# A decoder block in float32: the first feed-forward products of both blocks from rounded parts

## The chip, the cores and the metric

One core of a Trainium2 chip. The time is the device time of one execution in microseconds; the kernel before was run three times: 1431.43 us median, 1429.8 to 1434.38. The engines are TensorE (PE, with its weight loads as PEld), VectorE (DVE), ScalarE (ACT), GpSimd (POOL) and SyncE (SP, which only issues DMAs here). PSUM has eight banks of 128 x 512 float32.

## The reference, cut to what matters

Sixteen batches of 256 tokens with 256 features pass through three stages in a row; everything is float32.

```python
# A: self-attention, 16 heads, then a feed-forward with ReLU
xn = rms_norm(layernorm(x));  q, k, v = xn @ Wq, xn @ Wk, xn @ Wv        # q, k normalised by head
y = softmax(causal(q k + bias)) v @ Wo + x
z = rms_norm(y);  x1 = relu(z @ W1) @ W2 + y                            # W1 is 256 x 1024
# B and D: cross-attention to ctx, 8 heads, then a feed-forward with ReLU
q = layer_norm(layer_norm(x1) + attention(x1, ctx) @ Wo)
f = relu(q @ ffn_w1 + b1) @ ffn_w2 + b2                                 # ffn_w1 is 256 x 1024
# C and the end: nearest of 8 centroids per token, then that expert's gated feed-forward
```

The two products of the change are `z @ W1` and `q @ ffn_w1`.

## The kernel before, in words

The batches run through a software pipeline of five stages, P (load and statistics of x), A (self-attention and its feed-forward), B (cross-attention), D (the feed-forward of the second block) and C (norms and the nearest centroid). One turn works at stage P of a batch, A of the one before, B, D and C of those before that, so up to five batches are in flight. `PHASES` lists the turns: 0 "P", 1 "PA", 2 "PAB", 3 "PABD", then twelve alike "PABDC" (4 to 15, a hardware loop), 16 "ABDC", 17 "BDC", 18 "DC", 19 "C". So A runs in turns 1 to 16, D in 3 to 18. After the last turn the tokens are sorted by expert and 39 tiles of expert work follow (some 240 us); the change doesn't touch them.

Every engine has its own program, written out in order in a function `turn(it)`; all five are in order, and they meet only at semaphores. The work on PE is cut into jobs (A.xn, B.k, D.h0 ...). A job takes one PSUM bank. `BANK_OF` gives its bank; `claim` makes PE wait until all earlier jobs of that bank were read, `full` makes a reader wait for the job, and the reader's last instruction counts up `bank_free` (`e_sem`). Two entries matter below, both for bank 2, one after the other: `("D.q", 2)` and `("B.k", 2)` (line 93).

Order of a full turn on PE: transposes A.xn, B.ctx, D.q; A.qk0 and A.qk1 (8 records of 512 columns); B.k; transposes B.x; A.v; B.q_; D.h0; the rough scores B.m0 to B.m3; B.v; B.m4, B.m5; D.h1; B.m6, B.m7; D.h2; transposes A.q and A.k; D.h3; B.max; then `PLAN`, an order written out by hand of scores, weighed sums and eighths of D.out; then A.wo, B.wo, A.z (transposes of the block's sum), the four A.h, and A.out.

`cols_out` (line 1384) makes one D.h or A.h: 128 hidden rows by 256 tokens twice, each summed over two chunks of 128 features, four products of 128x128 weights by 256 columns. D.h reads `b_zT` (ACT's copy of D.q) and `w11`; A.h reads `a_xnT` (ACT's copy of A.z) and `w01`. ACT evacuates both hidden results with a ReLU.

At the head of a turn DVE does, in this order: `c_xs` (two instructions, line 1031, after POOL's `c_norms`), two reductions of A's squares (line 1091, each after ACT's square of A.qk), the low part of B.k (line 1056, after ACT's high part b_kh), the inverse lengths of A's heads (lines 1074 to 1085, with the low part of B.q_ between), a_hat, and the maxima of the rough scores (line 1114). ACT at the head: copies of A.xn, B.ctx, D.q; square of A.qk0; scaling of C's rows (after `c_xs`); square of A.qk1; two more scalings; b_kh. POOL at the end of a turn: a_rz (after ACT's sums a_ms, which follow A.z's copy), x_keep, the norms b_norm2, a_norms, c_norm, c_norms, b_norm, the last of which DVE needs for `b_xl` (line 994), the last instructions of its turn.

Stage B already uses rounded parts: b_kh, b_qh hold the values rounded to float32r, b_kl, b_ql the rests, and `scores_b` sums three products of them in strips of 32 rows.

Of the kernel before, what the change touches and what calls it, by code (L numbers as in the profile page):

```python
# [31 lines left out]
P = 128  # L32
# [13 lines left out]
SHARED = 22980  # L46
# [80 lines left out]

PHASES = [(0, 1, "P"), (1, 1, "PA"), (2, 1, "PAB"), (3, 1, "PABD"), (4, B - 4, "PABDC"), (B, 1, "ABDC"),
# [35 lines left out]
def _build(nc, d, ctx):  # L164
# [24 lines left out]
    rows_skip = nc.dram_tensor("rows_skip", (B * S, D), F32, kind="Internal")  # L189

# [49 lines left out]

    shared = sbuf(ctx, "shared", [P, SHARED])

    def carver():

        at = [0]

        def carve(name, shape, dt=F32):
            n = int(np.prod(shape[1:]))
            words = n if dt not in (F16, BF16) else n // 2
            at[0] += words  # L250
            assert at[0] <= SHARED, f"{name} finds no room"
            view = shared[0:shape[0], at[0] - words:at[0]]
# [98 lines left out]
    a_mv = sbuf(pa, "a_mv", [P, T, 2])
    a_sc = sbuf(pa, "a_sc", [P, 8, T])
    a_ss = sbuf(pa, "a_ss", [P, T, 2 * H0])
    a_rn = sbuf(pa, "a_rn", [P, T, 2 * H0])
# [3 lines left out]
    a_ms = sbuf(pa, "a_ms", [P, T])  # L358
    a_rz = sbuf(pa, "a_rz", [P, 2, T])
    flat_h = a_hT[:].rearrange("p j s -> p (j s)")  # L360
    onehot = flat_h[0:BUCKETS, 0:S]
    relb = sbuf(pa, "relb", [BUCKETS, H0])
# [10 lines left out]
        "a_p_used": H0 // GROUP, "a_rec": 3 * C, "a_ms": T, "a_rz": 2, "a_xy": 1,  # L373

        "b_loaded": 16, "b_stats": T, "b_mv": T, "b_norm": 2, "x1_kept": 1, "x1_kept2": 1, "b_xl": T, "b_hi": 2,
        "b_p_used": H1 // GROUP, "b_rec": 3 * C, "b_stats2": T, "b_mv2": T, "b_norm2": 2, "b_q": T, "b_qb2": 2,
# [89 lines left out]
    pa.close()  # L466
    up = sbuf(ctx, "up", [P, E, C, 2 * EH])
# [129 lines left out]
    def _(act):  # L597
# [20 lines left out]

        def evacuate(it, job, dst, view=None):

            src = full(act, it, job)[:]
            copy(dst, src if view is None else view(src)).then_inc(e_sem(job), 1)  # L622

        def turn(it):
# [10 lines left out]

            if A:
# [70 lines left out]
            if Bb:  # L707
                if Dd:
                    after(act, "x1_kept2", dd)
                copy(x1_keep[:], x1[:]).then_inc(sig["x1_kept"], 1)  # L710
            for what, st, n in PLAN:
# [9 lines left out]
                for head in n if what == "score" else ():  # L721
# [5 lines left out]
                    else:  # L727
# [220 lines left out]
    def _(dve):  # L948
# [33 lines left out]

        def stats(x, st, mv, s_stats, s_mv, batch):
# [41 lines left out]
        def turn(it):  # L1025
# [125 lines left out]
            if Bb:  # L1151
# [4 lines left out]
                taken(dve, it, "B.wo")  # L1156
                stats(b_q, b_st, b_mv2, "b_stats2", "b_mv2", b)
# [175 lines left out]
    def _(pe):  # L1333
# [58 lines left out]

        def scores_a(it, heads):
# [53 lines left out]
        def turn(it):  # L1447
# [75 lines left out]
            if Dd:  # L1523
                cols_out(it, "D.h3", b_zT, w11, 6)
# [67 lines left out]
            if A:  # L1592
                taken(pe, it, "A.z")
# [3 lines left out]
                for n in range(4):  # L1597
                    cols_out(it, f"A.h{n}", a_xnT, w01, 2 * n)
# [141 lines left out]
```

## Time and profile before

| | |
|---|---|
| median of 3 runs | 1431.43 us |
| profiled execution, its own time | 1430.63 us |
| its span | 1428.8 us |
| PE busy | 1275.9 us, 89% |
| weight loads busy | 929.8 us, 65% |
| DVE busy | 766.8 us, 54% |
| ACT busy | 583.0 us, 41% |
| POOL busy | 390.7 us, 27% |
| mean granted clock of TensorE | 0.961 |

Busy shares are means over the whole span, the expert work at the end among it. A matmul's recorded duration contains its way through the array, so what one costs in a row of them is the distance of their starts. In the timeline's rows `x8` means eight instructions of one kind that follow each other; the bracket is idle time of that engine ahead of the first one, and what ended it. Lines L622, L659, L1337 and L1372 are helpers' lines (a copy, a rounding copy, every product, every transpose), so a row is told apart by its tiles and its place. Many of stage B's, C's and D's tiles lie in one buffer and are all called `shared`.

### The profile page before, as it was taken

The page shows a single profiled execution, that of the slowest core. Times are in us where ns is not written, and L with a number is a line of the kernel's source. Part 1 is how long each engine was busy: PE and PEld are TensorE (multiplying, and loading weights), DVE is VectorE, ACT ScalarE, POOL GpSimd, SP SyncE. Part 2 cuts the span into 40 slices and gives each one's busy share as a digit, 9 for nine tenths or more (in the row PEclk, how much of TensorE's full clock was granted, in tenths as well). Part 3 has the DMA queues.
Part 4 walks back from the last instruction along what each step waited for, and adds up shares of the span by engine and source line. Part 5 has one row for each costly group of instructions (what it writes and reads, how often), then busy time and mean ns, then how long its engine had stood idle before and what let it go on. Part 6 is the DMA issues. An engine that isn't in the chain of part 4 may idle for free.

```text
span 1428.8 us, 27261 instructions
## 1 busy us (share of the span) xinstructions
PE 1275.9 (89%) x8838; PEld 929.8 (65%) x8839; DVE 766.8 (54%) x2053; ACT 583.0 (41%) x1253; POOL 390.7 (27%) x680
## 2 busy tenths in 40 slices
PE   6588999999999999999999999999987449999997
PEld 4365776767777776767777777767765325555554
DVE  5645566676766666676666666676643241121111
ACT  3424436363545536363544536363522212222221
POOL 2311121212141221213141221213122124444443
PEclk9598999999999999999999999999999669999999
DMA  8300000000000000000000000000054002112111
GB/s 273 97 8 9 16 1 31 1 29 0 29 29 0 29 0 29 0 29 0 29 29 0 29 0 29 0 29 22 2 192 177 30 22 62 53 56 60 59 55 38
DMA packets 44135, 56.69 MB, mean 40 GB/s; under 512 B 6486, under 2 KB 38016, under 8 KB 44097
## 3 DMA queue, kind: packets, MB, share of 16 engines
q1 hardware_dynamic: 37824, 41.23, 8.8%
q0 software_dynamic: 5616, 14.43, 3.5%
q10 hardware_dynamic: 656, 0.52, 0.1%
q8 instruction: 23, 0.38, 0.1%
q14 instruction: 16, 0.12, 0.0%
HBM read 40.44 MB, written 16.65 MB: 40 GB/s over the span
## 4 chain that ended last, share of the span: by engine, by line
PE 75%; DVE 10%; ACT 8%; issue 5%; POOL 1%; DMA 0%; ACTq 0%; DVEq 0%; SPq 0%; POOLq 0%
PE bank L1337 69%; PE bank L1372 2%; ACT a_p L725 2%; ACT shared L730 2%; PE bank L1519 2%; DVE a_p L1140 2%; DVE shared L1114 1%; PE bank L1664 1%; DVE a_sq L1108 1%; ACT shared L759 1%; ACT b_qh L659 1%; DVE a_split L1084 0%; DVE a_split L1083 0%; DVE shared L1291 0%; DVE a_split L1082 0%
## 5 line engine op out<-in xcount | busy, mean ns | idle before, releaser
L1337 PE MATMUL bank<-shared 128*128 128x256 f32 (+4 forms) x2242 | 447.8, 380 | 44.9 <-ACT shared L670 13.8
L1337 PEld LDWEIGHTS bank<-shared 128*128 128x128 f32 (+2 forms) x2242 | 318.1, 173 | 125.5 <-issue 31.5
L1140 DVE TENSOR_TENSOR a_p<-a_p,eb 128x385 f32<-128x385 f32 x256 | 126.2, 556 | 89.5 <-ACT a_p L725 89.5
L1337 PE MATMUL bank<-up,shared 128*128 x312 | 144.5, 606 | 11.0 <-issue 11.0
L725 ACT ACTIVATE a_p<-bank 128x385 f32<-128x385 f32 x256 | 105.1, 503 | 42.0 <-PE bank L1337 41.9
L869 POOL TENSOR_SCALAR a_rz<-a_ms 128x2 f32<-128x2 f32 x16 | 3.1, 191 | 431.7 <-ACT a_sq L736 431.7
L1337 PE MATMUL bank<-a_xnT,w 128*128 128x256 f32 x512 | 114.7, 382 | 1.4 <-ACT a_xnT L622 1.4
L1337 PE MATMUL bank<-w,a_hT 128*128 128x256 f32 x512 | 113.1, 379 | 0.0
L1314 DVE TENSOR_TENSOR shared<-bank,shared 128x512 f32<-128x512 f32 x39 | 27.0, 692 | 154.4 <-ACT shared L757 84.7
L622 ACT COPY a_xnT<-bank 128x512 f32<-128x512 f32 x32 | 18.8, 587 | 220.2 <-PE bank L1372 220.2
L1337 PEld LDWEIGHTS bank<-a_xnT,w 128*128 128x128 f32 x512 | 96.0, 190 | 18.1 <-issue 3.4
L1337 PEld LDWEIGHTS bank<-up,shared 128*128 128x128 f32 x312 | 57.1, 193 | 75.9 <-issue 75.8
L1337 PEld LDWEIGHTS bank<-w,a_hT 128*128 128x128 f32 x512 | 97.3, 190 | 13.2
L849 POOL TENSOR_TENSOR a_split<-a_sq,a_split 128x256 f16<-128x256 f32 x64 | 42.7, 695 | 200.2 <-ACT a_split L680 200.2
L1337 PE MATMUL bank<-down,shared 128*128 x312 | 75.7, 385 | 7.2 <-ACT shared L759 7.2
L1114 DVE TENSOR_REDUCE shared<-bank 128x2 f32<-128x512 f32 x128 | 79.4, 683 | 3.0 <-PE bank L1337 3.0
L730 ACT ACTIVATE shared<-bank 128x512 f32<-128x512 f32 x128 | 66.1, 603 | 33.5 <-PE bank L1337 32.9
L757 ACT ACTIVATE shared<-bank 128x512 f32<-128x512 f32 x39 | 23.3, 598 | 137.7 <-PE bank L1337 132.2
L1337 PEld LDWEIGHTS bank<-down,shared 128*128 128x128 f32 x312 | 57.6, 190 | 27.0 <-issue 20.9
L740 ACT ACTIVATE a_hT<-bank 128x512 f32<-128x512 f32 x64 | 38.2, 597 | 75.6 <-PE bank L1337 75.6
L1337 PE MATMUL bank<-a_p,a_v 128*32 128x256 f32 (+1 forms) x1024 | 58.5, 347 | 6.5 <-DVE a_p L1140 4.7
L912 POOL DMA_INDIRECT shared<-rows_x,shared x35 | 33.1, 945 | 112.9 <-PE bank L1639 107.7
(206 smaller groups left out, 2037.9 us busy)
## 6 DMA issues: line engine op xcount, KB each, us to landing
up<-in_L_ffn_up_w SPq DMA_DIRECT2D x8, 1024.0 KB, 14.4
x_in<-in_x SPq DMA_DIRECT2D x16, 256.0 KB, 2.7
shared<-in_ctx SPq DMA_DIRECT2D x16, 256.0 KB, 3.0
rows_x<-shared SPq DMA_DIRECT2D x16, 256.0 KB, 2.9
rows_skip<-shared SPq DMA_DIRECT2D x16, 256.0 KB, 3.1
down<-in_L_ffn_down_w SPq DMA_DIRECT2D x8, 512.0 KB, 12.5
toep<-a_hT SPq DMA_DIRECT2D x1, 3072.0 KB, 10.2
eb<-toep SPq DMA_DIRECT2D x4, 512.0 KB, 6.2
```

The costliest lines, as they stand in the source:

```text
L725: nc.scalar.activation(a_p[:, head % NPA], ps[:, 0:SCOLS], ACT.Exp).then_inc(e_sem(f"A.s{head}"), 1)
L730: nc.scalar.activation(b_p[:, head % NPB].rearrange("p t s -> p (t s)"), ps[:], ACT.Exp).then_inc(e_sem(f"B.s{head}"), 1)
L740: nc.scalar.activation(a_hT[:, 2 * n:2 * n + 2].rearrange("p j s -> p (j s)"), ps[:], ACT.Relu).then_inc(e_sem(f"A.h{n}"), 1)
L757: nc.scalar.activation(m_sg[:, u], bank[3 + 2 * u][:], ACT.Silu).then_inc(mig[u]["m_silu"], 1)
L849: ins = pool.tensor_tensor(a_split[:, t, H0:, slot, :], hat[:, H0:], a_split[:, t, H0:, 0, :], ALU.subtract)
L912: pool.indirect_dma_start(out=dst[:, u], out_offset=None, in_=src.ap(), in_offset=bass.IndirectOffsetOnAxis(ap=rows, axis=0)).then_inc(mig ...
L1114: dve.tensor_reduce(b_nm[:, n // 4, :, n % 4, 0:1], ps[:].rearrange("p (m s) -> p m s", s=S), AX_X, ALU.max, negate=True).then_inc(e_sem(f ...
L1140: tt(a_p[:, n_ % NPA], a_p[:, n_ % NPA], eb[:, n_], ALU.mult).then_inc(sig["a_p"], 1)
L1314: tt(m_h[:, u], bank[2 + 2 * u][:], m_sg[:, u], ALU.mult).then_inc(mig[u]["m_h"], 1)
L1337: return mm(out, lhsT=lhsT, rhs=rhs, start=first, stop=last, **kw)
L1372: ins = nc.tensor.transpose(ps[:, c * S + t * P:c * S + (t + 1) * P], x[:, t, c * P:(c + 1) * P], ident[:])
L1519: ins = nc.tensor.transpose(ps[:, g * P:(g + 1) * P], a_split[:, t, h:h + 2].rearrange("p h s d -> p (h s d)"), ident16[:])
```

## The change

From turn 3 on, A.h and D.h are taken from rounded parts: with w = w_hi + w_low and x = x_hi + x_low, all four in float32r, the sum w_hi x_hi + w_low x_hi + w_hi x_low goes to the same place in PSUM. Before, each was one float32 product. The second products (A.out, D.out) stay as they are, and so do the bank table and PE's order of jobs.

What else moves: ACT's copy of D.q (and of A.z) writes the rounded value and counts up a semaphore of its own; the bank is now freed by a new DVE instruction, `rest`, that subtracts the rounded value from the bank. DVE does D.q's behind the two reductions and ahead of B.k's low part, and A.z's behind B.wo's sum and ahead of b_q's statistics. The low parts of both weights are made once (turn 2), stored to DRAM by SP, and loaded again each turn, 1 MB each, over tiles that are free then: w01's over A's transposed q and k, w11's over b_p. The weights are rounded in place: w11 at the end of turn 2, w01 in turn 3 ahead of the scores. Some tiles are allocated in another order so that float32r views of them can be laid.

```diff
+SPLIT = ("w11", "w01",)
+SPLIT_FROM = 3
...
@@ SP, turn
+            if it.first == SPLIT_FROM - 1:
+                for n, name in enumerate(SPLIT):
+                    sp.wait_ge(s_low, n + 1)
+                    sp.dma_start(low_of[name].ap(), made_low[n % 2].bitcast(F32)).then_inc(s_low_out[name], 16)
+                for name in SPLIT:
+                    sp.wait_ge(s_low_out[name], 16)
...
+            if "A" in it.stages and it.first >= SPLIT_FROM:
+                full(sp, it, f"A.s{H0 - 1}")
+                sp.dma_start(flat(w01_low[:]).bitcast(F32), low_of["w01"].ap()).then_inc(s_low_in["w01"], 16)
+            if "B" in it.stages:
+                after(sp, "b_p_used", it.batch("B"))
+                sp.dma_start(flat(w11_low[:]).bitcast(F32), low_of["w11"].ap()).then_inc(s_low_in["w11"], 16)
...
@@ ACT, turn
             if Dd:
-                evacuate(it, "D.q", b_zT[:].rearrange("p c s -> p (c s)"))
+                copy(flat(d_qT_hi[:]), full(act, it, "D.q")[:]).then_inc(sig["d_qhi"], 1)
...
+            if it.first == SPLIT_FROM - 1:
+                round_aside((0, 1))
+            if it.first == SPLIT_FROM:
+                round_in_place(SPLIT[1:])
             for what, st, n in PLAN:
...
-            if A:
+            if A and it.first >= SPLIT_FROM:
+                copy(flat(a_zT_hi[:]), full(act, it, "A.z")[:]).then_inc(sig["a_zhi"], 1)
+            elif A:
                 evacuate(it, "A.z", a_xnT[:].rearrange("p c s -> p (c s)"))
...
+            if it.first == SPLIT_FROM - 1:
+                round_in_place(SPLIT[:1])
...
@@ DVE
+        def low_parts(which):
+            for n in which:
+                dve.wait_ge(s_hi, n + 1)
+                tt(made_low[n % 2], flat(weight[SPLIT[n]][:]), made_low[n % 2].bitcast(F32), ALU.subtract).then_inc(s_low, 1)
+        def rest(it, job, dst, hi, name, n=None):
+            ps = full(dve, it, job)
...
+                ins = tt(flat(dst), ps[:], flat(hi).bitcast(F32), ALU.subtract)
+            ins.then_inc(e_sem(job), 1)
...
                     dve.tensor_reduce(a_ss[:, t], a_sq[:, t].rearrange("p (h d) -> p h d", d=D0), AX_X,
                                       ALU.add).then_inc(sig["a_sumsq"], 1)
+            if Dd:
+                rest(it, "D.q", d_qT_low[:], d_qT_hi[:], "d_qhi")
             if Bb:
                 low("B.k", 1, b_kl, b_kh)
...
+            if it.first == SPLIT_FROM - 1:
+                low_parts((0, 1))
...
+            if A and it.first >= SPLIT_FROM:
+                rest(it, "A.z", a_zT_low[:], a_zT_hi[:], "a_zhi")
+            if Bb:
                 stats(b_q, b_st, b_mv2, "b_stats2", "b_mv2", b)
...
@@ PE
+        def split_cols_out(it, job, xT, xT_low, w, w_low, first_chunk, hi_ready=None):
+            ps = claim(pe, it, job)
+            for m in range(2):
+                at = slice((first_chunk + m) * P, (first_chunk + m + 1) * P)
+                for c in range(C):
+                    product(ps[:, m * S:(m + 1) * S], w[:, c, at], xT[:, c, :], c == 0, False)
+                for c in range(C):
+                    product(ps[:, m * S:(m + 1) * S], w_low[:, c, at], xT[:, c, :], False, False)
+                if m == 0 and hi_ready:
+                    taken(pe, it, hi_ready)
+                for c in range(C):
+                    ins = product(ps[:, m * S:(m + 1) * S], w[:, c, at], xT_low[:, c, :], False,
+                                  c == C - 1)
+            ins.then_inc(f_sem(job), 1)
...
                 taken(pe, it, "D.q")
-                cols_out(it, "D.h0", b_zT, w11, 0)
+                wait(pe, s_low_in["w11"], dd * 16 + 16)
+                split_cols_out(it, "D.h0", d_qT_hi, d_qT_low, w11_hi, w11_low, 0)
...
-                taken(pe, it, "A.z")
+                if it.first >= SPLIT_FROM:
+                    wait(pe, sig["a_zhi"], a - (SPLIT_FROM - 1) + 1)
+                    wait(pe, s_low_in["w01"], (a - (SPLIT_FROM - 1)) * 16 + 16)
+                else:
+                    taken(pe, it, "A.z")
...
                 for n in range(4):
-                    cols_out(it, f"A.h{n}", a_xnT, w01, 2 * n)
+                    if it.first >= SPLIT_FROM:
+                        split_cols_out(it, f"A.h{n}", a_zT_hi, a_zT_low, w01_hi, w01_low, 2 * n, "A.z" if n == 0 else None)
+                    else:
+                        cols_out(it, f"A.h{n}", a_xnT, w01, 2 * n)
```

## Rows read from the trace of the kernel before

**Rows 1.** The page: span, and the granted clock in 40 slices.
```profile
span 1428.8 us, 27261 instructions
PEclk9598999999999999999999999999999669999999
```

**Rows 2.** The page: the chain of waits that ended last, by engine.
```profile
PE 75%; DVE 10%; ACT 8%; issue 5%; POOL 1%; DMA 0%; ACTq 0%; DVEq 0%; SPq 0%; POOLq 0%
```

**Rows 3.** Timeline of all engines, end of one turn and head of the next.
```profile
647.16 0.59 ACT L622 COPY a_xnT<-bank 128x512 f32<-128x512 f32 x1 [6.98 <-PE bank L1372]
...
647.88 7.17 PE L1337 MATMUL bank<-a_xnT,w 128*128 128x256 f32 x32
...
648.75 0.19 POOL L869 TENSOR_SCALAR a_rz<-a_ms 128x2 f32<-128x2 f32 x1 [27.33 <-ACT a_sq L736]
...
654.88 7.07 PE L1337 MATMUL bank<-w,a_hT 128*128 128x256 f32 x32
...
659.99 0.22 POOL L814 TENSOR_SCALAR shared<-shared 128x2 f32<-128x2 f32 x1 [3.02 <-DVE shared L989]
...
664.86 0.70 POOL L808 TENSOR_TENSOR shared<-shared,mhalf 128x2 f32<-128x2 f32 x1 [0.18 <-POOL shared L837]
...
665.60 0.74 DVE L994 TENSOR_SCALAR shared<-shared 128x256 f32<-128x256 f32 x2 [1.62 <-POOL shared L808]
666.25 0.87 DVE L1031 SCALAR_TENSOR_TENSOR shared<-shared 128x256 f32<-128x256 f32 x2
666.68 1.90 PE L1337 MATMUL bank<-shared 128*128 128x256 f32 x8
...
667.58 0.57 ACT L645 ACTIVATE a_sq<-bank 128x512 f32<-128x512 f32 x1
...
668.19 0.69 DVE L1091 TENSOR_REDUCE a_ss<-a_sq 128x32 f32<-128x512 f32 x1 [0.46 <-ACT a_sq L645]
...
669.64 0.69 DVE L1056 TENSOR_TENSOR b_kl<-bank,b_kh 128x512 fp32r<-128x512 f32 x1 [0.77 <-ACT b_kh L659]
```

**Rows 4.** Timeline of PE alone, in the turn before.
```profile
613.95 0.50 PE L1337 MATMUL bank<-b_kh,b_qh 32*128 32x256 f32 x4 [0.96 <-DVE shared L1114]
...
626.01 0.29 PE L1337 MATMUL bank<-b_qh,b_kh 32*128 32x256 f32 x4
...
626.73 0.29 PE L1337 MATMUL bank<-b_qh,b_kl 32*128 32x256 f32 x4
...
634.48 0.51 PE L1337 MATMUL bank<-a_qT,a_kT 64*128 64x256 f16 x8
```

**Rows 5.** Timeline of all engines behind the head of the turn.
```profile
675.13 1.99 PE L1337 MATMUL bank<-shared 128*128 128x256 f32 x8 [0.49 <-ACT shared L670]
...
676.75 3.67 DVE L1114 TENSOR_REDUCE shared<-bank 128x2 f32<-128x512 f32 x6
...
678.09 0.50 PE L1337 MATMUL bank<-b_kh,b_qh 32*128 32x256 f32 x4 [0.96 <-DVE shared L1114]
...
681.54 1.28 DVE L1114 TENSOR_REDUCE shared<-bank 128x2 f32<-128x512 f32 x2
...
682.72 1.95 PE L1519 MATMUL bank<-ident,a_split 128*128 128x128 f16 x32
```

**Rows 6.** Timeline: weight loads of 8-column products (C.dist).
```profile
627.74 1.08 PEld L1337 LDWEIGHTS bank<-shared 128*128 128x128 f32 x9 [0.20 <-issue]
```

**Rows 7.** Timeline: weight loads of float32 products just ahead of A.h.
```profile
646.86 0.73 PEld L1337 LDWEIGHTS bank<-shared 128*128 128x128 f32 x4
```

**Rows 8.** Busy time by stretch, last turns; us of PE, PEld, DVE, ACT, POOL, then clock.
```profile
1054.69:1061.51 6.82, 4.94 (x12) 3.96 (x13) 1.20 (x2) 2.41 (x5) 0.00 (x0) 0.50 1.03 397
1092.24:1095.65 3.41, 0.66 (x4) 0.42 (x4) 2.25 (x8) 0.26 (x1) 0.91 (x2) 1.00 0.00 0
1095.65:1099.06 3.41, 3.03 (x7) 2.49 (x8) 2.27 (x8) 0.33 (x1) 0.92 (x2) 0.50 0.00 0
```

**Rows 9.** DMA issues: KB each, median us from issue to landing.
```profile
up<-in_L_ffn_up_w SPq DMA_DIRECT2D x8, 1024.0 KB, 14.4
```

More of the change, by code:

```diff
@@ L45 @@
 TILES_MAX = NT + E - 1
-SHARED = 22980
+SHARED = 23040
 QUARTERS = 4
@@ L189, in _build @@
     rows_skip = nc.dram_tensor("rows_skip", (B * S, D), F32, kind="Internal")
+    low_of = {name: nc.dram_tensor(f"low_{name}", (P, C * HID), F32, kind="Internal") for name in SPLIT}
     bank = [ctx.enter_context(nc.psum_tensor(f"bank{n}", [P, 512], F32)) for n in range(8)]
@@ L238, in _build @@
     s_fold = sem("bias_through_hidden_weights")
-    shared = sbuf(ctx, "shared", [P, SHARED])
+    b_kh, b_kl, b_qh, b_ql = (sbuf(ctx, name, [P, C, S], F32R) for name in ("b_kh", "b_kl", "b_qh", "b_ql"))
+    b_nmT = sbuf(ctx, "b_nmT", [P, C, S], F32R)
+    whole_shared = ExitStack()
+    shared = sbuf(whole_shared, "shared", [P, SHARED])
+    place = {}
     def carver():
@@ L248, in carve @@
             n = int(np.prod(shape[1:]))
+            place[name] = at[0]
             words = n if dt not in (F16, BF16) else n // 2
-            at[0] += words
+            start = at[0]
+            at[0] += -(-words // 8) * 8
             assert at[0] <= SHARED, f"{name} finds no room"
-            view = shared[0:shape[0], at[0] - words:at[0]]
+            view = shared[0:shape[0], start:start + words]
             if dt != F32:
@@ L351, in _build, with doubles @@
[L351 to L354, printed above, removed]
+    def doubles(stack, sizes, wanted):
+        made, at = {}, 0
+        for name, words in sizes:
+            if name not in wanted:
+                sbuf(stack, f"under_{name}", [P, words])
+                continue
+            alias, shape = wanted[name]
+            made[alias] = sbuf(stack, alias, shape, F32R)
+            if words > C * HID and name != "made0":
+                sbuf(stack, f"above_{name}", [P, words - int(np.prod(shape[1:]))])
+        return made
@@ new lines, in _build @@
+    starts = sorted((place[name], name) for name in place)
+    sizes = [(name, nxt - at) for (at, name), (nxt, _) in zip(starts, starts[1:] + [(SHARED, None)])]
+    at_f = [name for name, _ in sizes].index("b_f")
+    sizes[at_f:at_f + 3] = [("made0", C * HID)]
+    whole_shared.close()
+    r1 = doubles(ctx, sizes, {
+        "w11": ("w11_hi", [P, C, HID]), "b_zT": ("d_qT_hi", [P, C, S]), "b_yT": ("d_qT_low", [P, C, S]),
+        "b_p": ("w11_low", [P, C, HID]), "b_hT": ("a_hT_low", [P, J, S]), "made0": ("made0", [P, C, HID])})
@@ new lines, in _build, with in_a @@
+    w11_hi, w11_low, d_qT_hi, d_qT_low, a_hT_low = (r1[n] for n in (
+        "w11_hi", "w11_low", "d_qT_hi", "d_qT_low", "a_hT_low"))
+    made_low = [r1["made0"][:].rearrange("p a b -> p (a b)"), a_hT_low[:].rearrange("p a b -> p (a b)")]
+    pa = ExitStack()
+    in_pa = []
+    def in_a(name, shape, dt=F32):
+        words = int(np.prod(shape[1:])) // (2 if dt == F16 else 1)
+        in_pa.append((name, words))
+        return sbuf(pa, name, shape, dt)
+    w0qk = in_a("w0qk", [P, C, 2 * D])
@@ new lines, in _build @@
+    w0v = in_a("w0v", [P, C, D])
+    w0o = in_a("w0o", [P, C, D])
+    w01 = in_a("w01", [P, C, HID])
+    w02 = in_a("w02", [P, J, D])
+    ln0 = in_a("ln0", [P, 2, C])
+    eb = in_a("eb", [P, H0, SCOLS])
+    qscale = in_a("qscale", [P, T, 2 * H0])
+    x_in = in_a("x_in", [P, T, D])
+    x_keep = in_a("x_keep", [P, T, D])
+    a_xl = in_a("a_xl", [P, T, D])
+    a_xnT = in_a("a_xnT", [P, C, S])
+    a_sq = in_a("a_sq", [P, T, 2 * D])
+    a_hat = a_sq
+    a_split = in_a("a_split", [P, T, 2 * H0, 4, D0], F16)
@@ L356, in _build @@
+    a_qk = in_a("a_qk", [P, 2, H0 // 2, S], F16)
+    a_qT, a_kT = a_qk[:, 0], a_qk[:, 1]
+    a_v = in_a("a_v", [P, T, H0, 2 * D0])
+    a_p = in_a("a_p", [P, NPA, SCOLS])
+    a_yT = in_a("a_yT", [P, C, S])
+    a_hT = in_a("a_hT", [P, J, S])
+    a_st = in_a("a_st", [P, T, 6])
+    a_mv = in_a("a_mv", [P, T, 2])
+    a_sc = in_a("a_sc", [P, 8, T])
+    a_ss = in_a("a_ss", [P, T, 2 * H0])
+    a_rn = in_a("a_rn", [P, T, 2 * H0])
     a_nw = a_split[:].rearrange("p t h s d -> p (t h s d)").bitcast(F32)[:, 0:5 * T * 2 * H0].rearrange(
@@ L357, in _build, with flat @@
         "p (n h) -> p n h", n=5)
-    a_ms = sbuf(pa, "a_ms", [P, T])
-    a_rz = sbuf(pa, "a_rz", [P, 2, T])
+    a_ms = in_a("a_ms", [P, T])
+    a_rz = in_a("a_rz", [P, 2, T])
     flat_h = a_hT[:].rearrange("p j s -> p (j s)")
+    def flat(ap):
+        return ap.rearrange("p a b -> p (a b)")
+    s_hi, s_low, s_round = (sem(n) for n in (
+        "weights_rounded_aside", "weights_low_parts_made", "weights_rounded"))
+    s_low_out, s_low_in = ({name: sem(f"low_part_of_{name}_{way}") for name in SPLIT} for way in ("out", "in"))
@@ L372, in _build @@
         "a_squares": T, "a_sumsq": T, "a_rn": RN_STEPS, "a_hi": 2 * T, "a_lo_q": T, "a_lo_k": T, "a_p": H0,
-        "a_p_used": H0 // GROUP, "a_rec": 3 * C, "a_ms": T, "a_rz": 2, "a_xy": 1,
+        "a_p_used": H0 // GROUP, "a_rec": 3 * C, "a_ms": T, "a_rz": 2, "a_xy": 1, "a_zhi": 1, "a_hhi": 4,
         "b_loaded": 16, "b_stats": T, "b_mv": T, "b_norm": 2, "x1_kept": 1, "x1_kept2": 1, "b_xl": T, "b_hi": 2,
-        "b_p_used": H1 // GROUP, "b_rec": 3 * C, "b_stats2": T, "b_mv2": T, "b_norm2": 2, "b_q": T, "b_qb2": 2,
+        "b_p_used": H1 // GROUP, "b_rec": 3 * C, "b_stats2": T, "b_mv2": T, "b_norm2": 2, "b_q": T, "b_qb2": 2, "d_qhi": 1,
         "c_stats": T, "c_mv": T, "c_norm": 2, "c_gain": T, "c_x2": T, "c_stats2": T,
@@ L466, in _build @@
     pa.close()
+    pr = ExitStack()
+    r2 = doubles(pr, in_pa, {
+        "w01": ("w01_hi", [P, C, HID]), "w02": ("w02_hi", [P, J, D]), "a_xnT": ("a_zT_hi", [P, C, S]),
+        "a_qk": ("w01_low", [P, C, HID]), "a_p": ("w02_low", [P, J, D]), "a_yT": ("a_zT_low", [P, C, S]),
+        "a_hT": ("a_hT_hi", [P, J, S])})
+    w01_hi, w02_hi, a_zT_hi, w01_low, w02_low, a_zT_low, a_hT_hi = (r2[n] for n in (
+        "w01_hi", "w02_hi", "a_zT_hi", "w01_low", "w02_low", "a_zT_low", "a_hT_hi"))
+    weight = {"w01": w01, "w02": w02, "w11": w11}
+    weight_hi = {"w01": w01_hi, "w02": w02_hi, "w11": w11_hi}
+    low_place = {"w01": w01_low, "w02": w02_low, "w11": w11_low}
+    pr.close()
     up = sbuf(ctx, "up", [P, E, C, 2 * EH])
@@ L617, in bias_exp, with round_aside, round_in_place @@
                 nc.scalar.activation(part, part, ACT.Exp).then_inc(s_exp, 1)
+        def round_aside(which):
+            for n in which:
+                if n == 0:
+                    act.wait_ge(s_w, 4 * C + 3)
+                if n == 2:
+                    act.wait_ge(s_low_out[SPLIT[0]], 16)
+                copy(made_low[n % 2], flat(weight[SPLIT[n]][:])).then_inc(s_hi, 1)
+        def round_in_place(names):
+            act.wait_ge(s_low, len(SPLIT))
+            for name in names:
+                for half in range(2):
+                    part = slice(half * HID, (half + 1) * HID)
+                    copy(flat(weight_hi[name][:])[:, part], flat(weight[name][:])[:, part]).then_inc(s_round, 1)
         def evacuate(it, job, dst, view=None):
@@ L634, in scaled_rows @@
                                          ).then_inc(sig["c_rows"], 1)
+            if it.first == SPLIT_FROM:
+                for name in SPLIT:
+                    act.wait_ge(s_low_out[name], 16)
             if A:
@@ L710, in turn @@
                 copy(x1_keep[:], x1[:]).then_inc(sig["x1_kept"], 1)
+            if it.first == SPLIT_FROM - 1:
+                round_aside((0, 1))
+            if it.first == SPLIT_FROM:
+                round_in_place(SPLIT[1:])
             for what, st, n in PLAN:
@@ L981, in subtract_maxima, with rest_of_hidden @@
                 tt(eb[:, heads, 0:S], eb[:, heads, 0:S], top, ALU.subtract).then_inc(s_eb, 1)
+        def low_parts(which):
+            for n in which:
+                dve.wait_ge(s_hi, n + 1)
+                tt(made_low[n % 2], flat(weight[SPLIT[n]][:]), made_low[n % 2].bitcast(F32), ALU.subtract).then_inc(s_low, 1)
+        def rest(it, job, dst, hi, name, n=None):
+            ps = full(dve, it, job)
+            first = SPLIT_FROM - 1 if name[0] == "a" else 0
+            wait(dve, sig[name], (it.batch("D" if name == "d_qhi" else "A") - first) * PER_BATCH[name] + (n or 1))
+            if n:
+                ins = dve.scalar_tensor_tensor(flat(dst), ps[:], 0.0, flat(hi).bitcast(F32), ALU.max, ALU.subtract)
+            else:
+                ins = tt(flat(dst), ps[:], flat(hi).bitcast(F32), ALU.subtract)
+            ins.then_inc(e_sem(job), 1)
+        def rest_of_hidden(it, which):
+            for n in which:
+                part = slice(2 * n, 2 * n + 2)
+                rest(it, f"A.h{n}", a_hT_low[:, part], a_hT_hi[:, part], "a_hhi", n + 1)
         def stats(x, st, mv, s_stats, s_mv, batch):
@@ L1485, in turn @@
             if Dd:
+                if it.first == SPLIT_FROM:
+                    pe.wait_ge(s_round, 2)
                 taken(pe, it, "D.q")
-                cols_out(it, "D.h0", b_zT, w11, 0)
+                wait(pe, s_low_in["w11"], dd * 16 + 16)
+                split_cols_out(it, "D.h0", d_qT_hi, d_qT_low, w11_hi, w11_low, 0)
             def rough(jobs):
@@ L1506, in turn @@
             if Dd:
-                cols_out(it, "D.h1", b_zT, w11, 2)
+                split_cols_out(it, "D.h1", d_qT_hi, d_qT_low, w11_hi, w11_low, 2)
             if Bb:
@@ L1510, in turn @@
             if Dd:
-                cols_out(it, "D.h2", b_zT, w11, 4)
+                split_cols_out(it, "D.h2", d_qT_hi, d_qT_low, w11_hi, w11_low, 4)
             for t in range(T):
@@ L1523, in turn @@
             if Dd:
-                cols_out(it, "D.h3", b_zT, w11, 6)
+                split_cols_out(it, "D.h3", d_qT_hi, d_qT_low, w11_hi, w11_low, 6)
             if Bb:
@@ L1592, in turn @@
             if A:
-                taken(pe, it, "A.z")
+                if it.first == SPLIT_FROM:
+                    pe.wait_ge(s_round, 2 * len(SPLIT))
+                if it.first >= SPLIT_FROM:
[3 more added lines that the diff above has]
+                    taken(pe, it, "A.z")
                 if it.first == 1:
```

30 lines of the change are left out of this document (4 added, 26 removed).

## The prediction

> **What bounds the kernel now.** I read the page first: the span, and TensorE's granted clock, which stays at 9 tenths or more from the fifth slice to the one in which routing begins [rows 1]. Then the chain of waits: three quarters of the span lie on PE [rows 2]. That alone says that a cheaper product on PE is worth its full price, so the third view is the one that decides: the timeline of one steady turn, all engines [rows 3]. A turn repeats every 64.1 us (the wait of 0.96 us at 613.95 comes again at 678.09 [rows 4, 5]); twelve are alike. The reader is to see two things in it. PE goes from group to group without a hole from 647.88 on. And beside it runs a second chain that is nearly as long: POOL starts at 648.75 on what ACT makes right after A.z, works through its norms, waits once for DVE (3.02 us, up to 659.99), ends at 665.56, and DVE then makes b_xl (665.60), the routed rows (666.25 to 667.12) and the two reductions of the squares (the second at 668.19, because ACT's square at 667.58 comes after the scaling of those rows). Nothing of this holds PE today: B.k begins at 666.68, right behind A.qk1, because its bank 2 was emptied of D.q by ACT some 2.7 us earlier.
>
> **The products.** A float32 product 128x128 by 256 columns is two MATMUL records. Sixteen of them (32 records) take 654.88 - 647.88 = 7.00 us, 437.5 ns each [rows 3]. A rounded product is one record. Nothing in the trace shows one over all 128 rows. What it shows are sets of four in 32-row strips: seven sets from 626.01 to 626.73 are 0.72 us for six steps, 0.12 us a set [rows 4]. Their weight loads are 128 columns wide; a 128x128 load alone, where the matmuls are only 8 columns long, comes every (1.08 - 0.19) / 8 = 0.111 us [rows 6] (0.19 is one load). So three products cost 3 x 0.11 to 3 x 0.12; I take 0.115, 0.345 us against 0.4375, a gain of 0.092 us a product, 0.37 us per group of four (1.38 instead of 1.75), 1.48 us per sixteen. That holds if a load lies beside the matmul ahead of it. If it doesn't, a product is 0.111 + 0.12 = 0.23, three are 0.69, and sixteen cost 4.0 us more. In float32 it does lie beside: four loads stand within 0.73 us ahead of matmuls that follow each other every 0.219 us (7.00 / 32), with no 0.11 us between them [rows 3, 7]. I take overlap.
>
> The Trainium skill speaks against the change here: "TensorE: Matmul & The Clock Gate", Part 3 (The mechanism, what overlaps and what doesn't), holds that a weight load overlaps a running matmul only when the two use different row groups, which loads over all 128 rows never do. By that rule the change would cost 4.0 us per sixteen products instead of giving 1.48. The trace disagrees for float32 [rows 3, 7]; no run here shows it for rounded full-height products.
>
> **Block A, turns 3 to 16.** A.z leaves its bank twice: ACT rounds it (as long as the copy it replaces, 0.59), then DVE takes the rest (a subtraction of this size is 0.69 [rows 3]). DVE's rest ends at about 647.75 + 0.05 + 0.69 = 648.5; PE starts at 647.88, has four products (0.46) that need the high part alone, and waits 0.2 to 0.3. A.h then takes 48 x 0.115 + 0.25 = 5.8 instead of 7.0: 1.2 us earlier through A.out to the end of the turn. Queued behind this subtraction on DVE are the statistics of b_q, which POOL wants only at 651: hidden.
>
> **Block D, turns 3 to 18: the new wait.** The rest of D.q now empties bank 2, and it is DVE's: `rest(it, "D.q", ...)` stands behind both reductions. The bank table is untouched, so B.k, next in bank 2, waits for it. In the steady turn the second reduction starts at 668.19 and lasts 0.69; the subtraction 0.69 more: about 669.55. B.k moves from 666.68 to 669.55, a stall of 2.9 us. Does block A's 1.2 us pay for it? No: the second chain above hangs on A.z and ACT, then POOL and DVE, not on A.h; 669.55 stays, and PE arrives at 665.5 and idles 4.1 us. Behind B.k everything on PE and DVE moves by the 2.9: b_kl, the inverse lengths, B.q_.
>
> What D.h gives back, turn shifted [rows 5]: D.h0's 0.37 only lengthens the 0.96 us in which PE waits for DVE's first maxima (678.09), since DVE (busy with the second of them until 678.0) hangs on B.q_ ahead of D.h0: nothing. D.h1 to D.h3 give 0.37 each; the transposes between D.h2 and D.h3 (682.72) need banks that DVE frees at 682.2 and 682.8, just in time. ACT's first exponentials follow D.h3's evacuation in its queue and come as much earlier. So 1.1 us. Bounds 0.7 to 1.5. Net 2.9 - 1.1 = 1.8 us a turn.
>
> **The clock.** A hole of 4.1 us in every turn has no like in the steady part. In the last turns PE stands idle for nearly as long, and there the granted clock falls: after 2.75 us without work at 2.4 GHz comes a stretch of 3.41 us at 1.2 GHz with PE busy for 3.03, and elsewhere one of 6.82 us with PE busy for 4.94 [rows 8]. Half of that busy time is lost: 1.5 to 2.5 us. The steady 0.96 us wait lowers nothing. I take 2.0 a turn, all of it ahead of B.q_, on which DVE's chain hangs, so no slack takes it up; bounds 0 (clock holds) and 2.5.
>
> **Once.** Two 128x2048 roundings on ACT and two subtractions on DVE stand ahead of turn 2's scores; four copies of 512 columns would be 2.4, four subtractions 2.8, less the fixed parts, about 1.9 and 2.25. PE waits for the first multiplied scores, 1.9 + 2 x 2.25 later, of which some is covered: 5 (3 to 7). Turn 3's rounding of w01 (two of 1024, about 1.0 each) delays its first exponentials: 2. Rounding w11 at the end of turn 2 lies beside A.out.
>
> **DMAs.** Two 1 MB reloads a turn on SP. w01's starts when the last A scores are done (634.48 + 0.51) and must land by A.h0 (647.88): 12.9 us [rows 3, 4]. Loads of this size took 14.4 in a queue crowded with sixteen of them [rows 9]; here the queue is empty, so I cost it at nothing, and at up to 14.4 - 12.9 = 1.5 us a turn at worst. w11's follows it and has until the next turn's D.h0. SP's x load waits for a copy in the middle of the next turn anyway.
>
> **The sum.** Turns 4 to 16: 13 x (1.8 + 2.0) = 49.4. Turns 3, 17 and 18 have a D.q too; no steady neighbours, so I take 2 each: 6. Once: 7. Together 62 on 1430.63 (the profiled execution: span 1428.8 and 1.8 around it, 0.8 under the median of the three runs, so it may stand for it): 1493.
>
> **Rivals.**
> The clock holds. The stall stands, half clock doesn't come: 13 x 1.8 + 6 + 7 = 36, 1467. For it: in the trace the clock falls only near the start, in the last turns and at routing, never in a steady turn; against it: the idle time in rows 8 is shorter than 4.1 us.
>
> Faster: B.k isn't held. Place: DVE's rest of D.q; if it ran ahead of the reductions (or bank 2 weren't shared), B.k starts when A.qk1 ends; turns gain 1.2 + 1.1: 14 x 2.3 = 32, less 7: 1406. It decides as soon as the rest ends by 667.7 (stall under 1.1). For it: DVE's reductions are short and PE is the bound of the page; against it: DVE's queue is in order and the first of them starts at 667.05 only after c_xs. Halfway it would come out as no change.
>
> Loads don't overlap. A.h costs 4.0 more: PE itself reaches B.k at 670.7, the hole closes, the clock holds. D.h costs 4.0 more, of which D.h0's 1.0 falls into the 0.96 us wait. 14 x 7 + 10 = 108, 1539.
>
> The reload of w01 is late: 14 x 1.5 on top of the forecast, 1514.
>
> **How the numbers follow.** Forecast 0.62 (its own range 1476 to 1510: a clock loss of 1.0 to 2.5, and 3 us either way on what is done once), clock holds 0.19, faster or cancelling 0.12 (of it 0.03 within no change), loads 0.04, reload 0.03. The range reaches down over the held clock with its bounds (1446) and up to the late reload (1514); the case without a stall and the dear loads are left out. About 0.3% (4.3 us) is what a measurement of this kernel can tell from no change. Faster 0.09, same 0.03, slower 0.88.
>
> **What would show it.** B.k's first matmul idles for about 4 us on a DVE subtraction, in each of thirteen turns; the period is about 68 us; the granted clock has a half stretch after each such hole; A.h's 48 records take 5.5 to 6 us, D.h's 12 about 1.4. Wrong if B.k waits under 1 us, if the period is below 64, or if rounded products follow each other every 0.2 us.

## The result, and the profile after

The changed kernel takes 1487.93 us (median of 4 runs, 1484.87 to 1490.09) beside 1431.71 for the kernel before: a ratio of 1.039, 95% interval 1.0365 to 1.0415. It is slower by 56 us, where 62 were forecast. Of the executions counted below, one of the kernel before (1468.25 us) and one of the kernel with only D.h split (7105.73 us) stand apart and are left out of the ratios.

The page of the profiled execution (span, TensorE's granted clock in 40 slices, shares of the chain of waits by engine) answers to [rows 1, 2]:

```profile
span 1483.2 us, 28409 instructions
PEclk9698999999999999999999999999999759999999
PE 56%; DVE 14%; issue 10%; ACT 8%; POOL 8%; POOLq 1%; DMA 0%; DVEq 0%; ACTq 0%; SPq 0%
w_low<-low_w SPq DMA_DIRECT2D x30, 1024.0 KB, 4.8
```

PE's share of the chain fell from 75% to 56%, and POOL's rose from 1% to 8%: a chain over other engines has taken PE's place for a part of every turn. The clock's slices hardly show the half-clock stretches, which are too short for them. The last line is the reload of the low parts: 4.8 us from issue to landing, well within the 12.9 us there were.

The timeline of the same part of a turn as [rows 3], then of [rows 5] (start, length, engine, operation, idle time ahead of it and what ended it):

```profile
678.65 0.59 ACT L832 CAST a_zT_hi<-bank 128x512 fp32r<-128x512 f32 x1 [6.97 <-PE bank L1507]
...
679.34 0.69 DVE L1102 TENSOR_TENSOR a_zT_low<-bank,a_zT_hi 128x512 fp32r<-128x512 f32 x1 [0.32 <-ACT a_zT_hi L832]
679.36 0.50 PE L1472 MATMUL bank<-a_zT_hi,w_hi 128*128 128x256 f32 x2
...
680.23 0.19 POOL L973 TENSOR_SCALAR a_rz<-a_ms 128x2 f32<-128x2 f32 x1 [25.76 <-ACT a_sq L838]
...
681.85 0.40 PE L1472 MATMUL bank<-a_zT_hi,w_hi 128*128 128x256 f32 x2
...
682.09 0.40 PE L1472 MATMUL bank<-a_zT_hi,w_low 128*128 128x256 f32 x2
682.33 0.40 PE L1472 MATMUL bank<-a_zT_low,w_hi 128*128 128x256 f32 x2
...
685.41 7.07 PE L1472 MATMUL bank<-w,a_hT 128*128 128x256 f32 x32
...
691.68 0.22 POOL L918 TENSOR_SCALAR shared<-shared 128x2 f32<-128x2 f32 x1 [3.02 <-DVE shared L1117]
...
696.56 0.71 POOL L912 TENSOR_TENSOR shared<-shared,mhalf 128x2 f32<-128x2 f32 x1 [0.18 <-POOL shared L941]
697.30 0.74 DVE L1122 TENSOR_SCALAR shared<-shared 128x256 f32<-128x256 f32 x2 [2.79 <-POOL shared L912]
...
699.28 0.57 ACT L740 ACTIVATE a_sq<-bank 128x512 f32<-128x512 f32 x1
...
699.89 0.69 DVE L1219 TENSOR_REDUCE a_ss<-a_sq 128x32 f32<-128x512 f32 x1 [0.47 <-ACT a_sq L740]
700.49 0.68 DVE L1102 TENSOR_TENSOR d_qT_low<-bank,d_qT_hi 128x512 fp32r<-128x512 f32 x1
701.23 1.99 PE L1472 MATMUL bank<-shared 128*128 128x256 f32 x8 [3.86 <-DVE d_qT_low L1102]
...
712.72 0.50 PE L1472 MATMUL bank<-b_kh,b_qh 32*128 32x256 f32 x4 [1.28 <-DVE shared L1244]
```

The reader is to see the whole mechanism here. A.h is faster (679.36 to 685.41, 6.05 us instead of 7.00). POOL's chain, which hangs on A.z, takes no notice: it waits for DVE until 691.68, 13.03 us after A.z's evacuation, where it was 12.83 before. DVE's second reduction and, right behind it, the rest of D.q end at 701.17; B.k starts at 701.23 after 3.86 us in which PE had nothing. From A.z's evacuation to B.k it is 22.58 us, before 19.52. Further on the wait in front of the first maxima grew from 0.96 to 1.28 us.

PE alone, two more turns of the same kernel: B.k a turn earlier and a turn later.

```profile
633.23 2.60 PE L1472 MATMUL bank<-shared 128*128 128x256 f32 x8 [3.90 <-DVE d_qT_low L1102]
...
767.53 3.68 PE L1472 MATMUL bank<-shared 128*128 128x256 f32 x8 [3.86 <-DVE d_qT_low L1102]
```

And the busy time by stretch (length, busy us and instructions of PE, PEld, DVE, ACT, POOL, granted clock, DMA share, GB/s): B.k of the first turn shown; the hole and the stretch behind it in the later one.

```profile
701.23:705.00 3.77, 3.77 (x19) 3.35 (x20) 1.09 (x4) 1.07 (x2) 0.00 (x0) 1.00 0.00 0
763.70:767.60 3.90, 0.07 (x1) 0.07 (x1) 3.31 (x7) 2.37 (x5) 0.00 (x0) 1.00 0.00 0
767.60:771.01 3.41, 3.41 (x8) 2.63 (x9) 0.00 (x0) 0.00 (x0) 0.00 (x0) 0.50 0.00 0
```

The same B.k takes 1.99 us at 2.4 GHz and 3.68 us at 1.2. From 633.23 to 701.23 the period is 68.00 us, with a half-clock stretch in it; from 701.23 to 767.53 it is 66.30, without one. Before it was 64.1 in every steady turn. Ten of the turns 4 to 16 have such a stretch of 3.41 us.

Where the 54.4 us between the two spans arise is read from one landmark, the start of A.out (PE, first the kernel before, then the changed one; turn 3 and turn 16):

```profile
205.95 0.38 PE L1337 MATMUL bank<-w,a_hT 128*128 128x256 f32 x1
...
1039.90 0.38 PE L1337 MATMUL bank<-w,a_hT 128*128 128x256 f32 x1
```
```profile
214.77 0.38 PE L1472 MATMUL bank<-w,a_hT 128*128 128x256 f32 x1
...
1092.19 0.38 PE L1472 MATMUL bank<-w,a_hT 128*128 128x256 f32 x1
```

Up to turn 3: 214.77 - 205.95 = 8.8. Turns 4 to 16: (1092.19 - 214.77) - (1039.90 - 205.95) = 43.5. After that 54.4 - 52.3 = 2.1.

### The profile page after: what moved, and what is told of

The parts are those of the page before. It is cut to its first block, busy times and chain, and to the rows that moved or that the text cites. A ratio compares the mean times of both kernels' runs of the same rounds, so it can differ in the third digit from the quotient of the medians.

```text
span 1483.2 us, 28409 instructions
## 1 busy us (share of the span) xinstructions
PE 1264.2 (85%) x9318; PEld 936.9 (63%) x9319; DVE 788.3 (53%) x2085; ACT 592.9 (40%) x1259; POOL 403.4 (27%) x680
## 4 chain that ended last, share of the span: by engine, by line
PE 56%; DVE 14%; issue 10%; ACT 8%; POOL 8%; POOLq 1%; DMA 0%; DVEq 0%; ACTq 0%; SPq 0%
PE bank L1472 52%; POOL shared L912 3%; ACT a_p L824 2%; PE bank L1674 2%; ACT shared L829 2%; DVE a_p L1272 2%; PE bank L1507 1%; DVE shared L1244 1%; POOL a_sc L912 1%; PE bank L1828 1%; DVE shared L1114 1%; POOL x_keep L977 1%; DVE a_sq L1238 1%; DVE shared L1321 1%; ACT shared L863 1%
## 5 line engine op out<-in xcount | busy, mean ns | idle before, releaser
L1472 PE MATMUL bank<-shared 128*128 128x256 f32 (+4 forms) x1730 | 336.1, 387 | 89.7 <-DVE d_qT_low L1102 58.0
L1472 PEld LDWEIGHTS bank<-shared 128*128 128x128 f32 (+2 forms) x1730 | 227.6, 171 | 160.5 <-DVE d_qT_low L1102 54.4
L829 ACT ACTIVATE shared<-bank 128x512 f32<-128x512 f32 x128 | 66.1, 603 | 33.1 <-PE bank L1472 32.5
L1472 PE MATMUL bank<-d_qT_hi,w_hi 128*128 128x256 f32 x256 | 58.9, 312 | 11.6 <-DVE d_qT_low L1102 11.6
L1122 DVE TENSOR_SCALAR shared<-shared 128x256 f32<-128x256 f32 x64 | 25.5, 440 | 66.8 <-POOL shared L912 66.8
L1472 PE MATMUL bank<-w0qk,a_xnT 128*128 128x512 f32 x128 | 59.7, 609 | 0.7 <-ACT a_xnT L714 0.7
```

The source lines that it names most:

```text
L829: nc.scalar.activation(b_p[:, head % NPB].rearrange("p t s -> p (t s)"), ps[:], ACT.Exp).then_inc(e_sem(f"B.s{head}"), 1)
L1122: ts(out[:, t], x[:, t], mv[:, t, 0:1], scale[:, t:t + 1], ALU.subtract, ALU.mult).then_inc(sig[name], 1)
L1472: return mm(out, lhsT=lhsT, rhs=rhs, start=first, stop=last, **kw)
```

## The experiments

Two theories stood against each other: the **wait** (B.k is held because its bank is freed by a late DVE instruction, and the hole lowers the clock) and the **work** (the added subtractions, roundings and reloads are what costs).

**Banks exchanged.**

```diff
-    ... ("D.q", 2), ... ("B.k", 2), ... ("B.q_", 3)
+    ... ("D.q", 2), ... ("B.k", 3), ... ("B.q_", 2)
```

> The changed kernel with two entries of the bank table exchanged: B.k in bank 3, B.q_ in bank 2. B.q_ needs its bank when DVE's rest of D.q is done anyway. Theory (B.k waits for its bank): the hole of 3.9 us ahead of B.k goes, and with it the half-clock stretches; A.h gives 0.95 us a turn, of which about half is lost again because B.q_ then waits for ACT's copy of B.x, and D.h about 0.9; less some 7 to 9 us spent once: 1420, between 1408 and 1428, faster than the kernel before. Rival (the added work itself costs it: two subtractions a turn on DVE and 2 MB of reloads): the banks change nothing, 1470 or more.

Measured: 1424.9 us, 0.9966 of the kernel before (0.9953 to 0.998). Two entries of a table take 63 us off the changed kernel with all its added work in place. The timeline of the head of a turn:

```profile
663.70 1.89 PE L1472 MATMUL bank<-shared 128*128 128x256 f32 x8
...
667.04 0.68 DVE L1102 TENSOR_TENSOR d_qT_low<-bank,d_qT_hi 128x512 fp32r<-128x512 f32 x1
667.29 0.56 ACT L754 CAST b_kh<-bank 128x512 fp32r<-128x512 f32 x1
667.76 0.58 ACT L714 COPY shared<-bank 128x512 f32<-128x512 f32 x1
```
```profile
668.47 1.99 PE L1472 MATMUL bank<-shared 128*128 128x256 f32 x8 [0.71 <-ACT shared L714]
...
676.06 0.50 PE L1472 MATMUL bank<-b_kh,b_qh 32*128 32x256 f32 x4 [1.27 <-DVE shared L1244]
```

B.k starts without a wait, 3.3 us ahead of the rest of D.q. But B.q_ (668.47) now waits 0.71 us for ACT's copy of B.x, which stands behind the scaling of C's rows. The period is 63.13 us, 1.0 less than before, of 0.95 + 0.9 that A.h and D.h might give. What is missing is as much as A.h gave: from B.k to the first scores behind the maxima it is 12.36 us here (663.70 to 676.06), before 11.41 (666.68 to 678.09 [rows 3, 5]).

**The hole filled.**

```diff
                 taken(pe, it, "B.ctx")
+                if A and Dd:
+                    ps = claim(pe, it, "B.q_")
+                    for n in range(7):
+                        product(ps[:, 0:S], w1k[:, n % 2, 0:P], b_ctxT[:, n % 2, :])
                 cols_out(it, "B.k", b_ctxT, w1k, 0)
```

> The changed kernel with seven float32 products (3.06 us of work that nobody reads, into bank 3 ahead of B.q_) in front of B.k, in the turns that have A, B and D. They fit into the hole of 3.9 us. Theory (a half-clock stretch after the hole costs 1.7 us where it comes): the clock stays at its upper level in the steady turns, the period is 66.3 us in all of them, and the nine or ten stretches save 15 to 17 us: 1471, between 1468 and 1476, although PE does more. Rival (the lower clock costs nothing because PE waits for others anyway): within 3 us of 1488. Rival (the clock falls for another reason, say the dense rounded products): the stretches stay, 1488 to 1491.

Measured: 1470.42 us, 1.0279 (1.0261 to 1.0297). PE does 3 us more a turn and the kernel is 17.5 us faster than the changed one. B.k on PE, the granted clock of this run up to the end of turn 16, and behind it that of the changed kernel over the same turns:

```profile
695.92 1.35 PE L1472 MATMUL bank<-shared 128*128 128x256 f32 x5 [0.90 <-DVE d_qT_low L1102]
```
```profile
125.00:1078.00 953.00, 902.55 (x7707) 709.60 (x7700) 615.40 (x1606) 457.62 (x995) 236.53 (x455) 1.00 0.14 47
```
```profile
126.00:1105.00 979.00, 884.10 (x7540) 690.08 (x7536) 622.95 (x1625) 459.71 (x998) 243.76 (x472) 0.98 0.13 46
```

0.90 us are left of the hole. Turns 4 to 16 have no half-clock stretch (two stand in turn 3), and from turn 5 on each period is 66.3 us, the changed kernel's where its clock held. So ten stretches cost 17 us, 1.7 each, half of their 3.41 us; and the clock fell because of the hole, not for the rounded products, which are all still there. The wait itself isn't shortened by this, so 39 us to the kernel before remain.

**The wait alone.**

```diff
-                evacuate(it, "D.q", b_zT[:].rearrange("p c s -> p (c s)"))
+                copy(b_zT[:].rearrange("p c s -> p (c s)"), full(act, it, "D.q")[:]).then_inc(sig["d_qhi"], 1)
...
+            if Dd:
+                after(dve, "d_qhi", dd)
+                ps = full(dve, it, "D.q")
+                tt(b_yT[:].rearrange("p c s -> p (c s)"), ps[:], b_zT[:].rearrange("p c s -> p (c s)"),
+                   ALU.subtract).then_inc(e_sem("D.q"), 1)
             if Bb:
                 low("B.k", 1, b_kl, b_kh)
```

> The kernel before, all products in float32, with one thing of the change: ACT's copy of D.q no longer frees bank 2, and a DVE subtraction in the place of the new one does (its result is read by nobody). Theory (the wait is the cost): B.k is held 3 us in each of thirteen turns, A.h and D.h as before, nothing is spent once: 13 x 3.0 + 9 for turns 3, 17 and 18 = 48, 1480 if the clock holds, up to 1500 if it falls in every turn. Rival (the added work costs it): sixteen subtractions of 0.69 us are at most 11 us, 1432 to 1443.

Measured: 1497.42 us, 1.0466 (1.0447 to 1.0485). One subtraction a turn, 11 us of DVE in all, costs 66 us: more than the whole change.

```profile
684.54 0.59 ACT L622 COPY a_xnT<-bank 128x512 f32<-128x512 f32 x1 [6.98 <-PE bank L1377]
...
706.94 3.60 PE L1342 MATMUL bank<-shared 128*128 128x256 f32 x8 [2.73 <-DVE shared L1096]
```

The hole is 2.7 us here, since A.h isn't faster; in twelve of turns 4 to 16 a half-clock stretch comes with it (3.60 us for B.k in this one). The period is 68.8 with a stretch of 3.41 us, 70.1 with one of 6.83 and 67.1 without: 3.0 over 64.1 for the wait, 1.7 for the clock.

**Only D.h split.**

```diff
-SPLIT = ("w11", "w01",)
+SPLIT = ("w11",)
...
-                    if it.first >= SPLIT_FROM:
-                        split_cols_out(it, f"A.h{n}", a_zT_hi, a_zT_low, w01_hi, w01_low, 2 * n, "A.z" if n == 0 else None)
-                    else:
-                        cols_out(it, f"A.h{n}", a_xnT, w01, 2 * n)
+                    cols_out(it, f"A.h{n}", a_xnT, w01, 2 * n)
```

> The changed kernel with D.h split and A.h left in float32 (one weight rounded once instead of two, one reload a turn). Theory (POOL's chain from A.z to B.k fixes when B.k starts, so a faster A.h only lengthens the hole): without A.h's gain nothing is lost; the period without half clock stays 66.3 us, and the hole is 2.9 instead of 3.9 us, so the clock may fall less often: 1471 to 1486, not slower than the changed kernel. Rival (A.h's split pays a part back): slower than the changed kernel by up to 14 x 0.95 = 13 us, 1495 to 1501.

Measured: 1480.08 us, 1.0342 (1.032 to 1.0364), 8 us faster than with A.h split as well.

```profile
674.10 0.59 ACT L714 COPY a_xnT<-bank 128x512 f32<-128x512 f32 x1 [6.97 <-PE bank L1507]
...
696.47 2.75 PE L1472 MATMUL bank<-shared 128*128 128x256 f32 x8 [2.70 <-DVE d_qT_low L1102]
```

The hole is 2.70 instead of 3.86 us, and the period where the clock held 66.1 instead of 66.3. So A.h's 0.95 us was wholly lost in the hole, and making it possible cost 3.5 us once, 0.2 a turn, and one more half-clock stretch (ten instead of nine in turns 4 to 16). From A.z's evacuation to B.k it is 22.37 us here (674.10 to 696.47) and 22.40 with the wait alone (684.54 to 706.94), both with A.h in float32; with A.h split it is 22.58.

**Only A.h split.**

```diff
-SPLIT = ("w11", "w01",)
+SPLIT = ("w01",)
...
-                copy(flat(d_qT_hi[:]), full(act, it, "D.q")[:]).then_inc(sig["d_qhi"], 1)
+                evacuate(it, "D.q", b_zT[:].rearrange("p c s -> p (c s)"))
```

> The changed kernel with A.h split and D.h and D.q's evacuation as before (one weight rounded once, one reload a turn). Theory (what follows B.k in the head of a turn waits for ACT's copies of B.k and B.x, which stand behind the scaling of C's rows, at a time that POOL's chain sets): no hole at B.k, but of A.h's 0.95 us a turn 0.5 to 0.7 is lost in front of B.q_; 13 x 0.3 = 4 gained, 4 to 5 spent once: no change, 1428 to 1434. Rival (without D.q's wait A.h's gain arrives in full): 14 x 0.95 - 5 = 8 us faster, 1422.

Measured: 1432.89 us, 1.0014 (1.0003 to 1.0026): no hole at B.k, and nothing gained.

```profile
668.00 1.89 PE L1465 MATMUL bank<-shared 128*128 128x256 f32 x8
669.72 0.60 PE L1500 MATMUL bank<-ident,shared 128*128 128x128 f32 x4
670.16 1.89 PE L1465 MATMUL bank<-w0v,a_xnT 128*128 128x256 f32 x8
672.69 3.72 PE L1465 MATMUL bank<-shared 128*128 128x256 f32 x16 [0.64 <-ACT shared L711]
```

B.q_ waits 0.64 us for ACT's copy of B.x. The period is 64.0 us, 0.13 less than before where I had expected 0.3; up to turn 3's A.out the kernel has lost 3.1.

**Banks exchanged and C's rows later.** On top of the first experiment:

```diff
 DVE, head of the turn
-            if Cc:
-                after(dve, "c_norms", c)
-                ... (c_xs)
+            def c_scaled():
...
             def low_q():
+                if Cc:
+                    c_scaled()
                 if Bb:
                     low("B.q_", 2, b_ql, b_qh)
 ACT
-                    if t == 0 and Cc:
-                        scaled_rows()
...
             if Dd:
                 hidden(0)
+            if Cc:
+                scaled_rows()
+                ... (the two scalings of c_x2)
```

> The changed kernel with the exchanged banks, and C's routed rows out of the head of the turn: on DVE the two instructions stand in the idle time ahead of B.q_'s low part, on ACT the four scalings stand behind D.h0's evacuation. Theory: the 0.71 us in front of B.q_ goes, DVE's wait in front of the first maxima shrinks by at most as much, and turn 18's D.h no longer waits for POOL's norms: 13 x 0.6 to 0.9 and some 3 us at the end: 1413, between 1406 and 1419. Rival (the wait for B.x's copy is covered by the next one, DVE's maxima): within 4 us of the exchanged banks alone, 1421 to 1426.

Measured: 1406.49 us, 0.982 (0.9801 to 0.9839): the fastest of all, 25 us under the kernel before and 81 under the changed one. PE in the head of a turn:

```profile
659.54 1.89 PE L1472 MATMUL bank<-shared 128*128 128x256 f32 x8
661.26 0.60 PE L1507 MATMUL bank<-ident,shared 128*128 128x128 f32 x4
661.70 1.89 PE L1472 MATMUL bank<-w0v,a_xnT 128*128 128x256 f32 x8
663.43 1.89 PE L1472 MATMUL bank<-shared 128*128 128x256 f32 x8
...
670.93 0.50 PE L1472 MATMUL bank<-b_kh,b_qh 32*128 32x256 f32 x4 [1.27 <-DVE shared L1244]
```

No wait from A.qk to B.q_ (663.43); the one in front of the first maxima stays at 1.27. The period is 62.19 us, 0.94 less than with the banks alone, a little more than I had expected at most.

**C's rows later in the kernel before**, the same edit without any rounded product.

> The kernel before with C's routed rows moved in the same way, nothing else. Theory: there PE has no wait in the head that this shortens (the 0.96 us hangs on B.q_), so the steady turns stay at 64.13 us; turns 17 and 18 may give 2 to 6 us: 1424 to 1431. Rival (the gain of the run with rounded products comes from the order alone): as much faster than before as that one is than the exchanged banks, 1418 or less.

Measured: 1426.79 us, 0.9966 (0.9955 to 0.9977); the period is 64.12, unchanged, and the 4 us come from the last turns. The order alone is worth 4 us there and 18 with the rounded products and the exchanged banks. Beside this kernel, the rounded products and the exchanged banks together are worth 20 us (1406.49 against 1426.79); the banks alone weren't exchanged in a float32 kernel, where B.k doesn't wait [rows 3].

## Why the prediction was right, point by point

- **The stall.** B.k held by the rest of D.q: forecast 2.9 us, measured 3.06 from A.z's evacuation to B.k (22.58 - 19.52). Shown by exchanging the banks (it goes) and by the wait alone (3.0 with no product changed).
- **A.h's gain is lost.** The hole was forecast at 4.1 us and is 3.86. Shown by the run with only D.h split, where the hole is 2.70 and the kernel isn't slower. That the chain from A.z over POOL and DVE sets B.k's time is borne out by the distance from A.z's evacuation to B.k, which hardly depends on A.h (22.37 and 22.40 us with A.h in 7.00, 22.58 with A.h in 6.05); no run moved that chain itself.
- **The products.** 0.119 us each (681.85 to 685.41 is thirty of them in 3.56), within 0.11 to 0.12. The rival of loads that don't overlap falls: 0.119 holds a matmul and a load of 0.111 side by side. The Trainium skill's rule ("TensorE: Matmul & The Clock Gate", Part 3), by which a weight load overlaps a running matmul only where the row groups differ, isn't borne out by these full-height rounded products: their loads do overlap, at 0.119 us a product. A.h fell by 0.95 us instead of 1.2, D.h by about 0.9 a turn instead of 1.1, mostly by 0.115 for 0.119; the wait for A.z's rest (weight loads idle for 0.20) came as forecast.
- **The net of a turn** at full clock was forecast at 1.8 and is 2.2 (66.3 - 64.1), by the stall a little larger and D.h's gain a little smaller.
- **The clock.** Forecast 2.0 in each of thirteen turns, 26 us; measured 1.7 in ten of them, 17 us. This is the one term mis-sized by more than a few us: I had taken the middle of a 3.41 and a 6.82 us stretch, and the steady turns have only the short one, and not behind every hole. A net of a turn that came out larger than forecast takes a part of this back, so that the sum is nearer than its terms.
- **Once and the odd turns.** Up to turn 3 forecast 5 + 2 + 2 = 9, measured 8.8. That it fits so well is luck: PE works at half clock for 8.3 us in turn 2's scores, beside 5.8 before, and for 3.4 in turn 3, some 3 us lost (half of what came on top) that the forecast didn't have there. The last turns forecast 4, measured 2.1. Turns 4 to 16: 49.4 against 43.5.
- **The reload** costs nothing that could be seen (4.8 us of 12.9; the 14.4 that it was held against belongs to eight loads of 1 MB beside eight of half that size, not to sixteen of 1 MB). Nor is the period of the exchanged banks, with both reloads in it, longer than PE's own waits explain: 64.1 less 0.95 (A.h) and 0.9 (D.h), plus the 0.95 lost behind B.k, is 63.2, measured 63.13.
- **The rival on the other side** had its place right, but not its price: where B.k isn't held the kernel is faster, but at 1424.9 instead of the 1406 reckoned, 1.0 us a turn instead of 2.3, because the products give 1.9 and as much as A.h's part of it is lost again behind B.k. That the run with C's rows moved as well took 1406.49 is a coincidence: it rests on a second edit, part of whose gain (4 us in the kernel before) has nothing to do with the products.
- **The range** was drawn wider than its terms. Their bounds give 13 x (1.8 + 2.5) + 6 + 10 = 72, 1503, where the forecast's own range says 1510, and for a held clock at the lowest 13 x (2.9 - 1.5) + 6 + 4 = 28, 1459, where it says 1446. The measured time lies inside either way.
- **The signs.** B.k's wait on DVE, the period of about 68 us and the half-clock stretch came, the last two in ten of thirteen turns instead of all; A.h's 48 records took 6.05 us, just over the 5.5 to 6 that were given.

## What to carry to other kernels

When the reader that frees a buffer is moved to another engine, look up who is next in line for that buffer, and what stands ahead of the new reader in its engine's queue: here that was worth 63 us, settled by two numbers in a table. A gain on the busiest engine counts only up to the point where the next chain of waits catches up, so measure that second chain first, from a common event to the instruction where the two meet. An idle hole in front of dense matmuls can cost more than its length: with ten of thirteen holes here came a stretch at half clock, at 1.7 us each.

## What the runs showed of the hardware that had not been expected

In the turns 5 to 16 holes of 2.7 to 2.95 us lowered the clock in eleven of twelve turns in one kernel (the wait alone) and in eight of twelve in another (D.h alone), those of 3.7 to 4.1 us in ten of twelve (the changed kernel); holes of 0.90 us did in none. In turn 4 the hole is about 2.1 us, and the clock fell behind it in the first two and not in the changed kernel. The stretch behind a hole was 3.41 us in all these turns but two of the wait alone, where it was 6.83; it began between 0.7 us before the hole's end and 1.4 us behind it. So a longer hole isn't dearer by itself: 3.86 us cost no more clock than 2.7. What decides between the turns with and without a fall wasn't tried. And useless matmuls in the hole made the kernel 17.5 us faster.
